# Gate row in the expert slots, plain adds at the end, and prefills in pieces on ScalarE's queue

### What is the reference?

```python
sa, ca, ga, sb, cb, gb = silu(c) @ wmod            # six rows of 128 for each batch
ga, gb = sign * max(|.|, 0.25)                     # for both
h = layernorm(x) * (1 + ca) + sa
x = x + ga * causal_attention(h, 16 heads of 8)
h = layernorm(x) * (1 + cb) + sb
x = x + gb * moe(h)                                # returned
# moe: logits = h @ Wr + br, top 2 of 8 experts, gates = softmax of the two;
# each expert takes its first 1024 tokens (cap = N*K/E); per slot
#   gelu(h @ W1[e] + b1[e]) @ W2[e] + b2[e], times the gate,
# added back to the token. A token over the capacity adds nothing.
```

### What does the change do?

Four things change.

1. **Wider slot rows.** ROW becomes 2 x C + 2 = 258 floats: `gb` of the batch, h, gate, destination. SP writes the `gb` part of the rows in SBUF by a DMA from `modB` once for each batch (`load_gb`), and the scatter waits for it.
2. **The gate and `gb` are applied in the expert part.** DVE's multiplication of a tile by its gate (one instruction over 512 elements) becomes four `scalar_tensor_tensor` of 128 elements, (sum x gate) x gb. At the end only adds of the picks to x are left, all on DVE. The picks are stored in another order, (p j) in place of (j p), so that one partition's four rows lie together, 2048 bytes.
3. **Buffers and waits.** The slot rows have four buffers, laid over `prob`; the weights are laid over `vpad`. The loops over experts are written out. A slot load now waits for the tile four before it to be finished. POOL waits for each 128 slots instead of each 512. The last tile's second product goes to four PSUM banks, and is finished by 128 slots.
4. **Prefills.** Both go to ACT's queue, eight pieces each, at units 3, 8, ..., 38 of stage 0 (slots) and stage 1 (picks).

```diff
-ROW = C + 2
+ROW = 2 * C + 2
+MOD, H2, GATE, DEST = slice(0, C), slice(C, 2 * C), 2 * C, 2 * C + 1
+FILLS = 8
...
-        w1_sb = sb("w1_sb", [P, 2, FF])
-        w2_sb = sb("w2_sb", [P, 2, NF, C])
+        vflat = vpad[:, :, :, :, :].rearrange("p a j h c -> p (a j h c)")
+        w1_sb = vflat[:, 0:2 * FF].rearrange("p (a f) -> p a f", a=2)
...
+        def down_bank(n, j):
+            return (5, 6, 7, 4)[j] if n == 2 * E - 1 else 4 + n % 2
...
+            def load_gb(b, par):
+                if earlier(b, 2):
+                    sp.wait_ge(S[f"scattered{b % 2}"], 16 * 2 * NT * (b // 2))
...
+                sp.dma_start(rows[:, par, :, :, MOD].rearrange("p k j c -> p (k j) c"),
+                             modB[:, b, None, 3 * C:4 * C].to_broadcast([P, 2 * NT, C]))\
+                  .then_inc(S[f"gb_in{b % 2}"], 16)
             def step(t, u):
                 prep, att = t + 2, t
                 if begun(att):
                     load_maxima(att, u, 1)
-                prefill(t)
+                if begun(t - 1):
+                    load_gb(t - 1, 1 - u)
...
+            def load_slots(n):
+                if n >= 4:
+                    sp.wait_ge(S["y_done"], NT * (n - 3))
+                    sp.wait_ge(S["dest_done"], n - 3)
+                sp.dma_start(slotin[:, n % 4], slots[n * T:(n + 1) * T, :].rearrange("(j p) c -> p j c", p=P))\
+                  .then_inc(S[f"slot_in{n % 4}"], 16)
...
-            pv = picks.rearrange("(k b j p) c -> b k p j c", k=2, b=B, p=P)
+            pv = picks.rearrange("(k b p j) c -> b k p j c", k=2, b=B, p=P)
...
         @block.scalar
+            def prefill(n):
+                if n == 0:
+                    act.wait_ge(S["consts"], 8)
+                if n < FILLS:
+                    z = slice(n * (E * CAP // P // FILLS), (n + 1) * (E * CAP // P // FILLS))
+                    act.dma_start(slots.rearrange("(p n) c -> p n c", p=P)[:, z, :],
+                                  empty[:, None, :].to_broadcast([P, E * CAP // P // FILLS, ROW]))\
+                        .then_inc(S["prefilled"], 16)
+                else:
+                    ...
             def step(t, u):
                 for s in range(UB):
+                    if t in (0, 1) and s % 5 == 3 and s // 5 < FILLS:
+                        prefill(t * FILLS + s // 5)
...
         @block.vector
+            def gated(n, j):
+                stt(yout[:, n % 2, j], ysum[:, j], slotin[:, n % 4, j, GATE:GATE + 1], slotin[:, n % 4, j, MOD],
+                    ALU.mult, ALU.mult).then_inc(S["y_done"], 1)
...
+            def add(b, k):
                 if k:
                     dve.wait_ge(two_in[b], 16)
+                    dve.wait_ge(S["x2_low"], b + 1)
                 elif b % 4 == 0:
                     dve.wait_ge(low_in[b // 4], 16 * 4)
-                tt(two[:, b, k], two[:, b, k], modB[:, b:b + 1, 3 * C:4 * C].to_broadcast([P, NT, C]),
-                   ALU.mult).then_inc(S["two_gb"], 1)
...
+                tt(xall[:, b], xall[:, b], two[:, b, k], ALU.add).then_inc(S["x2" if k else "x2_low"], 1)
```

More of the change, by code:

```diff
@@ L596, in _ @@
             pe.wait_ge(S["o_copied"], 2 * B)
[L597 to L609, removed]
+            slots_T(0)
+            slots_T(1)
+            up(0)
+            for n in range(2 * E):
                 if n + 1 < 2 * E:
-                    up(n + 1, (n + 1) % 4, (n + 1) // 4)
+                    up(n + 1)
                 if n + 2 < 2 * E:
-                    slots_T(n + 2, (n + 2) % 4, (n + 2) // 2)
-                down(n, n % 4, n // 2)
+                    slots_T(n + 2)
+                if n == 2 * E - 1:
+                    pe.wait_ge(S["slot_T"], 2 * E)
+                    pe.wait_ge(S["y_add"], 2 * E - 1)
+                down(n)
         @block.scalar
@@ L1080, in _, with add_bias_of @@
-            with dve.Fori(1, E // 2 - 1) as i:
-                for q in range(4):
-                    slots_copy(4 * i + q + 2, (q + 2) % 4, 2 * i + (q + 2) // 2)
-                    finish(4 * i + q, q, 2 * i + q // 2)
-            def scale(b, k):
+            def add_bias_of(n, j):
+                dve.wait_ge(S["y_mm"], n + j + 1)
+                if j == 0:
+                    dve.wait_ge(S["y_done"], NT * n)
+                tt(ysum[:, j], ps[:, down_bank(n, j), j * P:(j + 1) * P], b2_sb[:, n // 2], ALU.add)\
+                    .then_inc(S["y_add"], 1)
+                dve.wait_ge(S["y_add"], n + j + 1)
@@ new lines, in gated, with finish @@
+            def gated(n, j):
+                stt(yout[:, n % 2, j], ysum[:, j], slotin[:, n % 4, j, GATE:GATE + 1], slotin[:, n % 4, j, MOD],
+                    ALU.mult, ALU.mult).then_inc(S["y_done"], 1)
+            def finish(n):
+                if n == 2 * E - 1:
+                    dve.wait_ge(S[f"picked{n % 2}"], 16 * NT * (n // 2))
+                    for j in range(NT):
+                        add_bias_of(n, j)
+                        gated(n, j)
+                    return
+                add_bias(n)
+                if n >= 2:
+                    dve.wait_ge(S[f"picked{n % 2}"], 16 * NT * (n // 2))
+                for j in range(NT):
+                    gated(n, j)
@@ L1100, in _ @@
-            for n in range(2 * E - 4, 2 * E):
+                tt(xall[:, b], xall[:, b], two[:, b, k], ALU.add).then_inc(S["x2" if k else "x2_low"], 1)
+            dve.wait_ge(S["b_in"], 32)
+            slots_copy(0)
+            slots_copy(1)
+            for n in range(2 * E):
                 if n + 2 < 2 * E:
-                    slots_copy(n + 2, (n + 2) % 4, (n + 2) // 2)
-                finish(n, n % 4, n // 2)
+                    slots_copy(n + 2)
+                finish(n)
             for k in range(2):
```

165 lines of the change are left out of this document (67 added, 98 removed).

### Where does the old version spend its time?

How to read it: one execution, slowest core, us unless ns; L and a number is a source line. 1 busy time by engine, 2 the same in 40 slices (tenths; PEclk the granted TensorE clock), 3 DMA queues, 4 the chain that set the end, 5 groups by cost and what they waited for, 6 DMA issues and landing times.

```text
span 652.8 us, 11137 instructions
## 1 busy us (share of the span) xinstructions
PE 490.7 (75%) x3670; PEld 276.2 (42%) x3670; DVE 373.7 (57%) x889; ACT 317.9 (49%) x725; POOL 342.8 (53%) x609
## 2 busy tenths in 40 slices
PE   1408799539999989989989999885306999999800
PEld 0203334214455445445445554332203777777700
DVE  7307967526777888788778788522221232332385
ACT  1302166418687776776777767774212433344100
POOL 6310144304563784875865857768370355445573
PEclk9999979859999999999999999999556999999955
DMA  7353539963750540540632610020002233332175
GB/s 203 133 138 74 148 72 159 163 148 125 237 111 3 147 95 31 132 88 34 154 66 70 135 33 7 11 70 12 3 15 69 73 103 96 97 97 55 52 220 149
DMA packets 57148, 62.44 MB, mean 96 GB/s; under 512 B 6413, under 2 KB 49141, under 8 KB 54662
## 3 DMA queue, kind: packets, MB, share of 16 engines
q1 hardware_dynamic: 52998, 56.39, 35.9%
q0 software_dynamic: 4096, 5.38, 2.8%
HBM read 36.93 MB, written 27.41 MB: 99 GB/s over the span
## 4 chain that ended last, share of the span: by engine, by line
PE 47%; POOL 12%; issue 11%; DVE 10%; ACT 8%; DMA 7%; SPq 4%; POOLq 0%; ACTq 0%; DVEq 0%
PE ps L571 9%; PE ps L588 8%; PE ps L459 7%; PE ps L441 6%; PE ps L422 5%; ACT prob L680 4%; DVE negmax L832 4%; POOL slots_dram L1242 3%; POOL prob L1200 3%; DMA krows<-k_parts_dram 2%; SPq L298 2%; DMA k_parts_dram<-kpart 2%; PE ps L425 2%; POOL xall L1294 2%; PE ps L390 1%
## 5 line engine op out<-in xcount | busy, mean ns | idle before, releaser
L832 DVE TENSOR_REDUCE negmax<-ps 128x1 f32<-128x512 f32 (+3 forms) x352 | 213.0, 632 | 101.6 <-PE ps L425 101.6
L680 ACT ACTIVATE prob<-ps 128x512 f32<-128x512 f32 (+1 forms) x352 | 188.1, 557 | 118.8 <-PE ps L441 116.3
L1200 POOL TENSOR_SCALAR_AFFINE_SELECT prob<-prob 128x128 f32<-128x128 f32 (+2 forms) x352 | 121.1, 357 | 146.2 <-ACT prob L680 142.9
L422 PE MATMUL ps<-krows,qrows 96*128 96x128 bf16 (+3 forms) x512 | 133.0, 312 | 47.8 <-DMA krows<-k_parts_dram 40.3
L441 PE MATMUL ps<-qrows,krows 128*128 128x128 bf16 (+3 forms) x512 | 128.4, 304 | 17.9 <-ACT prob L680 16.7
L1280 POOL DMA_INDIRECT picks_dram<-qrows,dest x64 | 63.7, 995 | 73.6 <-DVE qrows L1071 58.0
L459 PE MATMUL ps<-prob,vpad 128*32 128x128 f32 (+3 forms) x1024 | 89.7, 445 | 3.1 <-POOL prob L1200 2.9
L425 PE MATMUL ps<-mask,identb 128*128 128x128 bf16 (+2 forms) x352 | 88.4, 251 | 0.0
L757 ACT ACTIVATE qrows<-ps,b_sb 128x512 f32<-128x512 f32 x64 | 44.0, 687 | 89.8 <-PE ps L571 88.2
L422 PEld LDWEIGHTS ps<-krows,qrows 96*128 96x128 bf16 x512 | 45.5, 99 | 94.8 <-DVE negmax L832 44.8
L1242 POOL DMA_INDIRECT slots_dram<-rows,index x64 | 64.7, 1011 | 18.2 <-issue 17.7
(11 more groups left out here) (140 smaller groups left out, 549.5 us busy)
## 6 DMA issues: line engine op xcount, KB each, us to landing
qrows<-q_parts_dram SPq DMA_DIRECT2D x48, 192.0 KB
krows<-k_parts_dram SPq DMA_DIRECT2D x48, 192.0 KB
slots_dram<-empty SPq DMA_DIRECT2D x1, 4160.0 KB, 32.6
qrows<-slots_dram SPq DMA_DIRECT2D x16, 260.0 KB, 2.9
picks_dram<-zeros SPq DMA_DIRECT2D x1, 4096.0 KB, 14.3
w_sb<-in_w SPq DMA_DIRECT2D x16, 256.0 KB, 3.1
krows<-picks_dram SPq DMA_DIRECT2D x16, 256.0 KB, 5.0
q_parts_dram<-qpart SPq DMA_DIRECT2D x8, 384.0 KB, 2.9
```

Source lines behind the costliest of these rows:

```text
L422: mm(bank[:, i * w:(i + 1) * w], qrows[0:SROWS, u, h, qb * P:(qb + 1) * P], krows[0:SROWS, u, h, 0:w], start=(i == 0), stop=False, skip_gr ...
L680: fn(prob[:, s % PRING, 0:w], ps[:, TB + s % 2, 0:w], ACT.Exp, scale=SCALE)\
L832: red(negmax[:, half, NT - 1 - kind, pos:pos + nh], ps[:, SB_ + sbank(s), 0:nh * w].rearrange("p (n w) -> p n w", n=nh), AX.X, ALU.max, ne ...
L1200: sel_(out=blk, in_=blk, compare_op=ALU.is_ge, fill=0.0, base=0, pattern=[[0, nh], [1, P]], channel_multiplier=-1).then_inc(S["masked"], 1)
```

### How fast was the old version?

| What | Value |
|---|---|
| median of three runs | 651.64 us |
| span of the profiled execution | 652.8 us |
| PE busy | 490.7 us (75%) |
| DVE busy | 373.7 us (57%) |
| POOL busy | 342.8 us (53%) |
| ACT busy | 317.9 us (49%) |
| DMA | 62.44 MB, mean 96 GB/s |
| mean granted TensorE clock | 0.918 |

### Faster or slower?

Change in run time: -1.3%.

| Kernel | median us (range) | ratio to before, 95% interval | span of the profiled execution |
|---|---|---|---|
| before | 650.86 (648.38 to 652.63) | 1 | 652.8 |
| changed | 642.29 (641.27 to 646.27) | 0.9872 [0.9834, 0.991] | 640.0 |

The change makes the kernel faster, by 1.3% in the medians. 634 us was forecast: 642 lies inside the range, but the gain is about half of the forecast one.

The account below looks back on a forecast made before the run. TensorE was taken as the bound, with DVE and POOL setting the pace at the end. Span 652.8 - 14.1 + 1.5 + 0.9 - 6.5 = 634.6 us, median 633.4, stated as 634; 8 in 10 range 626 to 644.

Parts of the forecast that it names:

- The bound: Whole kernel: TensorE stalls 17.1 us behind the slots' fill on SP's queue, then sets 7.44 us a tile in the expert part.
- The seam: Between stages 0 and 1: TensorE's wait for k rows falls from 17.1 to 5 us; with the clock, -14.1 us.
- The clock's 2 us: After the stall between stages 0 and 1: the time lost to TensorE's half clock is gained, 2 us (0 to 2.5).
- The 50 us for the fill: Slots' fill in stage 0: an estimate from cutting transfers at 256 B boundaries, 30 x 5 / 3 = 50 us; 40 was taken.
- From span to median: Whole kernel: the runs' median was taken as 1.2 us under the span, so 634.6 became 633.4 us.
- Issues on ACT: Stages 0 and 1: 16 DMA issues, mostly hidden in ACT's idle time, 0.1 us each, +1.5 us (0 to 10).
- Start of the expert part: First slot load, hidden by nothing: 516 KB in place of 260 delays TensorE's transposes, +0.9 us (0.3 to 2.5).
- End: After the last sends: only adds remain on DVE, DMA loads and stores become the bound, -6.5 us (-0.7 to -8.4).
- Fully hidden: Rival between stages 0 and 1: fill takes 34 us or less, stores pass beside it, no stall, 627.5 us; chance 0.12.
- Priced by bytes: Rival in stage 0: fill takes 59 us, ACT's sixth piece and after hold ACT, 643 us; chance 0.14.
- The held exponentials: Rival in stage 0: ACT stands at each piece, so q and k of batch 2 are late, 658 us or more; chance 0.04.
- the end without gain: Rival at the end: stores find the DMA busy, -0.7 in place of -6.5, 640 us; chance 0.10.

Follow-up runs that it names:

- a: The changed kernel with each prefill as one whole DMA on SP's queue, as in the kernel before: 656.22 us, ratio 1.0082.
- d_quiet: The changed kernel with prefill pieces only at units 1, 6, 11 and 16, slots in stages 0 and 1, picks in 2 and 3: 626.56 us, ratio 0.9633.
- b: The kernel before with only the prefills moved to ACT's queue in eight pieces each, slot rows still 520 B: 642.32 us, ratio 0.9892.
- c: The changed kernel with each prefill as one DMA on ACT's queue, at unit 3: 646.41 us, ratio 0.996.
- d1: d_quiet with the picks in their old order, so SP loads runs of 512 B in place of 2048: 628.2 us, ratio 0.9662.
- d3: d_quiet with a multiplication by gb put back on DVE ahead of each of the 16 adds: 629.64 us, ratio 0.9684.
- d2: d_quiet with the last tile finished in one piece of 512 slots, in one PSUM bank: 627.76 us, ratio 0.9644.
- d4: d_quiet with a small memset on POOL after the last store has landed: 634.24 us, ratio 0.9767.

### Why the prediction came out as it did

**The bound.** Right: the wait was the fill's, on SP's queue (a, d_quiet), and TensorE sets the tiles' pace; DVE in the expert part costs nothing: four `scalar_tensor_tensor` at 346 ns lie under TensorE as expected.

**The seam: the step that failed.** "If both queues get turns, a store of 3.2 us takes 5 to 7, and the loads some 2 longer", and so a stall of 5 us. The k store took 10.23 us and the loads 14.8 for 8.7, a stall of 11.6. The fill's own time was near (through at 126, about 130 counted, ACT never held); its price for the neighbours was not. I had the transfers share the engines, and the loads did not get a share: 0.09 MB against the fill's 1.02 from 120 to 126. They waited for the rest of the fill, some 6 us, and then took about their time alone. By this the fill's end, and hardly the store's, would set when the loads land; no run tests it.

The stores did get turns, but late. In b and in the changed kernel the k store takes about one piece's landing (7.4 and 6.4; 10.2 and 9.0), which are two points and no rule: in c it takes 14.07 beside one DMA of 60.3 us. How the 16 engines choose between queues was not isolated.

The clock's 2 us, counted as gained, were not: half clock cost 60.97 - 41.47 - 17.1 = 2.4 us before and 55.44 - 41.47 - 11.6 = 2.4 now. Even behind b's stall of 5.3 us, the size that I forecast, it is 1.5. Of the 8.6 us by which the seam was missed (-5.5 for -14.1), 6.6 are the stall and 2.0 the clock.

The Trainium skill, "DMA: Bandwidth & Descriptors" (Issuing engines are not separate DMA queues), has it that spreading over issuing engines saves only issue time. Nothing here speaks against it: the step from a to c, 24.3 to 16.2 us, came with an earlier start, and the pieces (4.6 us more) and their placement (all of it) are another matter. The 50 us for the fill that I estimated from the same page were too long: about 40.

**From span to median.** The span came out at 640.0 against 634.6, 5.4 us over. I then took the median to lie 1.2 us under the span, from before's one profiled execution; that was a long one, and the changed kernel's median lies 2.3 us over its span. This step made 3.5 us of the miss.

**Issues on ACT,** +1.5 us: little of it is seen (stage 1 +0.7, stage 0 -0.8 up to the first q product; ACT's busy and idle are 20.9 and 20.3 us there, as in the earlier trace rows). Pieces of the picks' fill and `load_gb`: 0, as forecast. The +1.4 us up to the last scatter need not be an effect of the change: that stretch is 286.9 us in d_quiet and d1, 288.4 in d3 and 288.8 in d2, whose instructions are the same there. It differs by that much between profiled executions, for a reason that is open.

**Start of the expert part.** +0.9 forecast; from the last scatter to the first transposes 5.21 us before, 6.13 now, +0.92. The load runs at 377 GB/s, faster than the 307 I took.

**End.** -6.5 forecast, -9.0 measured. I read before's row at 632.13 as the start of the second picks; by the kernel's order it is the last pair of the first, which DVE reached late, behind an add that took 4.60 us (627.60) while POOL made three. The second start at 633.94, at 1.44 us a batch and not 1.9. With before's time scale (+3.82 us) the sends end at 626.9 (627.1 forecast) and SP loads from 628.2 (628.3). DMA is the bound, as forecast, but the last store is issued at 639.5, not 640.5: stores at 346 GB/s at share 1.15 in place of 297. The rest, 1.5 us, is that I read the 5.8 us behind the last store's issue as its landing. It was POOL's drain; the landing took about 2.1 (647.02 to 649.1). Now 4.3 us pass there (635.72 to 640.0).

**Rivals.** "Fully hidden" fell: the stores and loads do not pass beside the fill. d_quiet comes to its 627 by keeping the fill away from them. "Priced by bytes" gave 643, near the measured 642.3, by a cause that did not occur (no issue of a piece on ACT took over 435 ns). The held exponentials and the end without gain fell.

### What carries over to other kernels?

A background transfer should be placed by what is due beside it, not only by whose queue it is on: a store and a load that depend on each other can each be held by it (+7.1 and +6.1 us here). Keep the DMA engines free from the issue of such a store to the landing of its load, and cut the fill so that it fits in the quiet stretches; the same bytes then cost nothing at the seam here (41.47 us with rows of 1032 B, 41.46 with 520 B). A change that widens a buffer pays for its fill too: compare it once with the fill out of the way, or its gain is not seen. When a change moves a transfer to another queue, look whether it also starts at another time. At the end of a program, look at which engine's drain ends last. And take the profiled execution's own time beside its span, before spans are compared or turned into medians.

### What was not expected of the hardware?

- POOL's closing drain ends 6.0 us after its last instruction, be it an add, a send or a small memset (5.9 to 6.0 in before, changed, d4), against some 0.6 us for SP after the last landing.
- Rows of 1032 B from a broadcast source went at 234 to 261 GB/s, of 520 B at 143, with the DMA engines full in both: 30 and 36 us for as many rows, so nearly a price for each row.
- One 8256 KB DMA landed in 40.4 us on SP's queue, with SP's stores behind it, and in 60.3 us on ACT's, with them beside it. The last 13 of these 60.3 are a tail: 8.31 of its 8.45 MB had gone by 132, 47 us after the issue.
- Loads issued behind a fill on another queue moved 0.09 MB in 6 us while the fill moved 1.02 (changed, 120 to 126), and 1.03 MB in the 6 us after it.
